# Moving the start-up clears of a DTW and mixture-of-experts kernel from GpSimd to VectorE

**Trace summary.** How to read it: one execution, slowest core, us unless ns; L and a number is a source line. 1 busy time by engine, 2 the same in 40 slices (tenths; PEclk the granted TensorE clock), 3 DMA queues, 4 the chain that set the end, 5 groups by cost and what they waited for, 6 DMA issues and landing times.

```text
span 889.1 us, 18697 instructions
## 1 busy us (share of the span) xinstructions
PE 669.3 (75%) x5073; PEld 552.6 (62%) x5074; DVE 633.0 (71%) x1969; ACT 444.1 (50%) x1057; POOL 284.2 (32%) x434
## 2 busy tenths in 40 slices
PE   0777766004888058883099999999999999999993
PEld 0666655002333027763079898988988999899983
DVE  3799957079977877998167777776776777777752
ACT  1788858616887253433044444444444444444440
POOL 5166635056624000777502112122122222122211
PEclk9999968556999578765589999999999999999997
DMA  3475683570004005576611111111111111111100
GB/s 111 136 201 172 188 195 61 78 252 13 16 16 136 2 28 190 169 229 209 207 47 42 38 50 49 48 48 48 48 32 48 48 48 49 49 53 51 34 9 1
DMA packets 74115, 76.59 MB, mean 86 GB/s; under 512 B 25722, under 2 KB 67647, under 8 KB 73792
## 3 DMA queue, kind: packets, MB, share of 16 engines
q1 hardware_dynamic: 64928, 50.39, 21.4%
q0 software_dynamic: 6944, 17.01, 5.5%
q10 hardware_dynamic: 2176, 8.39, 2.9%
HBM read 52.64 MB, written 23.70 MB: 86 GB/s over the span
## 4 chain that ended last, share of the span: by engine, by line
PE 52%; DVE 19%; POOL 10%; issue 7%; DMA 7%; ACT 2%; SPq 1%; POOLq 0%; DVEq 0%; ACTq 0%
PE bank L1293 8%; PE bank L1294 8%; PE bank L1295 8%; PE bank L1312 8%; PE bank L1310 8%; PE bank L1311 8%; POOL sorted_rows L511 7%; DVE work L927 4%; DMA w_mem<-in_x 3%; DVE work L851 3%; PE bank L1277 2%; POOL work L492 2%; DMA dist_rows<-w_mem 2%; DMA work<-dist_rows 1%; DVE work L876 1%
## 5 line engine op out<-in xcount | busy, mean ns | idle before, releaser
L707 ACT ACTIVATE work<-bank,b_s,relu_scale 128x256 f32<-128x256 f32 x312 | 159.0, 560 | 202.8 <-PE bank L1295 199.9
L520 POOL DMA_INDIRECT out<-work x78 | 86.3, 1106 | 355.9 <-DVE work L1133 335.3
L1293 PE MATMUL bank<-work,w_mem 128*128 128x256 f16 x624 | 171.1, 274 | 1.1 <-DVE work L1106 1.1
L1294 PE MATMUL bank<-work,w_mem 128*128 128x256 f16 x624 | 171.1, 274 | 0.0
L1295 PE MATMUL bank<-work,w_mem 128*128 128x256 f16 x624 | 171.0, 274 | 0.0
L1312 PE MATMUL bank<-w_mem 128*128 x624 | 170.1, 273 | 0.0
L1311 PE MATMUL bank<-w_mem 128*128 x624 | 170.1, 273 | 0.0
L1310 PE MATMUL bank<-w_mem 128*128 x624 | 170.1, 273 | 0.0
L1116 DVE CAST w_mem<-work 128x512 f16<-128x512 f32 x156 | 66.4, 425 | 117.2 <-ACT work L707 115.9
L1118 DVE TENSOR_TENSOR w_mem<-work,w_mem 128x512 f16<-128x512 f32 x156 | 108.0, 693 | 5.4
L1211 PE MATMUL bank<-w_mem,diag 128*128 128x512 f32 x128 | 70.3, 632 | 32.2 <-issue 19.3
(11 more groups left out here) (218 smaller groups left out, 1300.6 us busy)
## 6 DMA issues: line engine op xcount, KB each, us to landing
work<-sorted_rows SPq DMA_DIRECT2D x39, 260.0 KB, 2.7
w_mem<-in_x SPq DMA_DIRECT2D x32, 256.0 KB, 3.3
w_mem<-in_L_ffn_W ACTq DMA_DIRECT2D x8, 1024.0 KB, 6.8
w_mem<-in_L_ffn_W SPq DMA_DIRECT2D x8, 1024.0 KB, 10.5
work<-in_x SPq DMA_DIRECT2D x6, 1024.0 KB, 6.7
dist_rows<-w_mem SPq DMA_DIRECT2D x32, 78.2 KB
w_mem<-in_ctx SPq DMA_DIRECT2D x32, 77.0 KB
b_all<-in_ctx SPq DMA_DIRECT2D x8, 308.0 KB
```

Source lines behind the costliest of these rows:

```text
L520: gp.indirect_dma_start(out_rows, bass.IndirectOffsetOnAxis(ap=tile_in[:, q, t, C_ID:C_ID + 1].bitcast(I32), axis=0), y_o[:, q % OUTS, t, ...
L707: last = sc.activation(h_f[:, j, (c % 2) * TR:(c % 2 + 1) * TR], bank[1 + j][:, (c % 2) * TR:(c % 2 + 1) * TR], ACT.Relu, bias=b1_s[:, bas ...
L1293: te.matmul(to, hi, x_hi[:, u, d, :], start=(d == 0), stop=False)
L1294: te.matmul(to, hi, x_lo[:, u, d, :], start=False, stop=False)
```

**Starting point.**

| what | before |
|---|---|
| time, median of 3 (lowest, highest) | 890.46 us (888.46, 890.53) |
| the profiled execution: its own time, its span | 890.87 us, 889.1 us |
| mean granted TensorE clock | 0.881 of full speed |
| busy: TensorE, VectorE, ScalarE, GpSimd | 669.3, 633.0, 444.1, 284.2 us |
| DMA busy, tenths, in the first six of 40 equal slices (22.2 us each) | 3, 4, 7, 5, 6, 8 |
| first x transpose on TensorE | starts 21.53 us into the span |

**Task.**

```python
# x: 32 x 256 x 256, ctx: 32 x 77 x 256, 8 experts, D = 256, F = 1024, all f32
def align_one(small, large):                     # small = ctx[b], large = layernorm(x[b])
    Dm = sqrt(max(aa + bb - 2 * small @ large.T, 0))   # 77 x 256 distances
    R = dtw_cost(Dm)                                   # R[i,j] = Dm[i,j] + min(up, left, diag)
    i_idx, j_idx, valid = backtrack(R, 77, 256)        # the cheapest path, backwards
    return zeros(256, D).at[j_idx].add(small[i_idx] * valid)

def ffn(xt):                                     # top-1 of 8 experts for each token
    p = softmax(xt @ Wr + br); gate = max(p); e = argmax(p)
    xn = layernorm(xt) * ln_g + ln_b
    return (relu(xn @ W1[e] + b1[e]) @ W2[e] + b2[e]) * gate

x = x + vmap(align_one)(ctx, layernorm(x))
x = x + ffn(layernorm(x))
```

**Change tried.** VectorE makes `ones_f` and clears `c_t`, `norms`, `c_logits` and `dist` as its first five instructions. The identity's second half (an affine_select) follows the identity's memset on GpSimd directly and has a signal of its own. TensorE waits for `ones_f` before the sum over the router's weights and for the identity before its first transpose, and no longer for the rest of the constants. ScalarE and GpSimd wait for the clears only at the first deviation and at the first write of `dist`. GpSimd still makes all other constants and fills `cost`.

```diff
-        N_CONST = 13
+        N_CONST = 11
@@ gpsimd
             link(gp.memset(ident[:, :], 0.0))
+            gp.affine_select(out=ident[:, :], in_=ident[:, :], compare_op=ALU.not_equal, fill=1.0, base=0,
+                             pattern=[[-1, P]], channel_multiplier=1).then_inc(sig["ident_made"], 1)
             link(gp.memset(tri[:, :], 1.0))
             link(gp.memset(minus_h[:, :], 0.0))
             link(gp.memset(pad_rows[:, :], 0.0))
             gp.memset(ones_h[:, :], 1.0).then_inc(sig["const_made"], 1)
-            gp.memset(ones_f[:, :], 1.0).then_inc(sig["const_made"], 1)
             for k in range(2):
                 gp.iota(phi[:, k * P:(k + 1) * P], [[1 + k, P]], base=(127, 256)[k], **imprecise).then_inc(sig["const_made"], 1)
...
-            gp.affine_select(out=ident[:, :], in_=ident[:, :], compare_op=ALU.not_equal, fill=1.0, base=0,
-                             pattern=[[-1, P]], channel_multiplier=1).then_inc(sig["const_made"], 1)
-
...
-            gp.memset(c_t, 0.0).then_inc(sig["a_cleared"], 1)
-            gp.memset(norms, 0.0).then_inc(sig["a_cleared"], 1)
-            gp.memset(c_logits[:, :, :], 0.0).then_inc(sig["a_cleared"], 1)
-            gp.memset(dist, BIG).then_inc(sig["a_cleared"], 1)
             gp.memset(cost, BIG).then_inc(sig["cost_filled"], 1)
             pool.wait_ge(sig["const_made"], N_CONST)
-            pool.wait_ge(sig["a_cleared"], 4)
             pool.wait_ge(sig["cost_filled"], 1)
@@ gpsimd, finish_dist
+                if b == 0:
+                    pool.wait_ge(sig["a_cleared"], 4)
@@ scalar, deviations
+                if i * AR + q == 0:
+                    act.wait_ge(sig["a_cleared"], 4)
                 act.wait_ge(sig["var_ready"], i * AR + q + 1)
...
-            act.wait_ge(sig["a_cleared"], 4)
             pipeline(act, B, AR, [(1, deviations), (4, sum_norms), ...
@@ vector
             link = Chain(dve, sig["dve_chain"])
+            ve.memset(ones_f[:, :], 1.0).then_inc(sig["ones_made"], 1)
+            ve.memset(c_t, 0.0).then_inc(sig["a_cleared"], 1)
+            ve.memset(norms, 0.0).then_inc(sig["a_cleared"], 1)
+            ve.memset(c_logits[:, :, :], 0.0).then_inc(sig["a_cleared"], 1)
+            ve.memset(dist, BIG).then_inc(sig["a_cleared"], 1)
@@ vector, centre_router
-                    dve.wait_ge(sig["a_cleared"], 2)
+                    dve.wait_ge(sig["a_cleared"], 4)
                     dve.wait_ge(sig["wr_sum_done"], 1)
@@ tensor
-            pe.wait_ge(sig["const_made"], N_CONST)
-
-
+            pe.wait_ge(sig["ones_made"], 1)
             pe.wait_ge(sig["small_loaded"], 16 * 5)
             for c in range(KD):
                 last = te.matmul(bank[7][:, 0:E], ones_f[:, :], wr[:, c, :], start=(c == 0), stop=(c == KD - 1))
             last.then_inc(sig["wr_sum_done"], 1)
+            pe.wait_ge(sig["ident_made"], 1)
```

**Outcome.** About level: a run takes 0.31% less time than it did.

| what | before | after |
|---|---|---|
| time, median of 20 (lowest, highest) | 890.52 us (886.11, 893.73) | 887.18 us (883.92, 889.62) |
| ratio after / before, 95% interval | | 0.9969, 0.9954 to 0.9983 |
| the profiled execution: its own time, its span | 890.87, 889.1 us | 883.92, 882.2 us |
| busy: TensorE, VectorE, ScalarE, GpSimd | 669.3, 633.0, 444.1, 284.2 us | 663.6, 640.5, 444.6, 280.0 us |
| first x transpose on TensorE | 21.53 us | 12.36 us |

The kernel is faster by 0.31%, 1.5 to 4.1 us by the interval. The profiled execution after is the fastest of its 20, so the 7 us between the two profiled executions overstate the change.

What follows compares the result with a forecast made beforehand. The prediction took GpSimd to bound the kernel at the start. 9.5 to 12 us gained, less 2 to 4.6 given back, made about 7.5 us net, so 883 us, range 877 to 888.5 us.

Steps and rivals of the forecast that it cites:

- The clears fit into VectorE's idle time: Start of VectorE: five memsets, an estimated 2.15 us, fit nearly into its 3.29 us of idling for the first x.
- The identity stays behind the time without issue: GpSimd's start: if 9.20 us without issue precede the affine_select, identity at about 11.9 us, first x transpose 9.5 us earlier.
- What is given back at the start: DTW table's 4.64 us fill falls into the running pipeline; VectorE may stand for most of it: 2 to 4.6 us lost.
- head start: Start of the pipeline: first normalising some 12 us earlier, first x transpose 9.5 us earlier; 9.5 to 12 us gained.
- The lead at the start goes through to the end: Behind the start: the sum has no loss term there, so about 7.5 us net counts as the whole gain.
- The rival: Start: identity stays behind the 9.20 us wait, pipeline stands through whole fill, transfers take the rest: 893 us; slower given 0.07.

**Why the prediction was right in its direction and too large in its size.**

The forecast was 883 us, 7.5 us below the kernel before; measured were 887.18 against 890.52 us, 3.3 us, with 1.5 to 4.1 us by the interval. By the means of three traces after and two before, the end comes 4.7 us earlier.

**Main cause of the gain.** With the clears on VectorE, ScalarE's first work no longer waits for GpSimd: its table load starts at 6.58 us instead of 15.83, and the first normalising at 10.2 us instead of 20.8. With the clears moved and the identity left where it was, the ratio was 0.9933 and, in a second run beside the changed kernel on one chip, 0.9966, where the whole change had 0.9969. So the moved clears with the changed waits bring the gain, and none is shown for the identity's new place: with the identity put back it came 3.3 us later, but the second normalising then got through ahead of the fill of the DTW table, and the third product came 0.9 us earlier than in the changed kernel.

**The clears fit into VectorE's idle time: right.** Estimated were 2.15 us; the five memsets run from 0.88 to 3.39 us, ahead of the first x at 5.15 us. That x came 1.7 us later than before (3.42 us): the first 1 MB transfer of W1, which had waited for the clears, is now issued at 0.79 us instead of 15.37 and runs at the same time. That it delays x is read from the traces and was not tested.

**The identity stays behind the time without issue: right.** The prediction left open whether GpSimd's 9.20 us without issue would precede the affine_select too, and put the identity at 11.9 us then. They do (10.39 us), the identity is made at 11.65 us and the first x transpose starts at 12.36 us instead of 21.53. The Trainium skill, "GPSIMD Engine Reference", section 2.1 "Instruction dispatch", tells of code loaded at run time and puts about 6 us on the first call to a freshly loaded kernel. The waits in these traces are longer, 7.0 to 11.5 us, and no run here shows what fills them.

**What is given back at the start: about the size that was forecast, but only in part for its reason.** The prediction took 2 to 4.6 us off a head start of 9.5 to 12 us, for VectorE's stand during the fill. The head start was 10.1 us at the first normalising, and 6.3 us were left at the sixth, so 3.8 us went. (At the third the lead is only 4.1 us, but at the fourth it is 6.9.) The lead at TensorE's products shows where:

- 1.2 us went between the first normalising and the first product, where the lead is 8.9 us. TensorE's first work waits for the router's small inputs, which land only at 11.09 us, and for the identity at 11.65. The prediction looked at the identity and not at the inputs.
- 2.1 us went between the first product and the second. The second normalising fell whole into the fill and took 5.01 us instead of the 0.72 of the first; it ended at 19.26 us, just behind the fill's end at 18.80. That stretched the distance of the two products from 5.2 us to 7.3. VectorE had just stood 1.43 us for the sum over the router's weights; without that the normalising, at 14.25 us, would by estimate have come ahead of the fill, which begins at 14.15.
- 0.5 us went by the fourth product, nearly all of it in the one trace of three in which the third product took 2.01 us instead of 1.08.

The Trainium skill, "SBUF — State Buffer", section "SBUF: two separate sides", says that VectorE and GpSimd share a port pair as an exclusive lock: of a VectorE instruction in a two-port performance mode and a GpSimd instruction, the one that starts first has it for the whole instruction, and the other fully blocks. The trace agrees for tensor_scalar, which ended just behind the fill here (5.01 us) and in the kernel before (1.99 us); a reciprocal, a tensor_tensor and two bn_aggr ran during the fill of the kernel before in 0.17, 0.16 and 0.25 us. No run took the stand away and left all else as it was. With the fill moved ahead of the identity VectorE went through, but the identity came 3.8 us later, and the ratio was 0.9964; with the fill cut into 14 pieces VectorE stood through all of them, and the ratio was 0.9963.

TensorE's clock has a part in the start of both kernels. The kernel before runs its first two products at the lower level, 2.00 us each and about 5 us apart, until they take 1.08 us and come 3.1 us apart. With matmuls put ahead of them in that kernel the first product took 1.08 us, the sixth sequence came 2 us earlier, and the ratio was 0.9973.

**The lead at the start goes through to the end: the step that failed.** The prediction's sum holds nothing for what comes behind the start. Between the sixth and the 21st sequence 2.3 us more were lost, and the lead fell from 6.3 us to 4.0. VectorE sets the pace there, busy for 54.7 of 55.8 us before. By the means of the traces about 1.5 of the 2.3 us are longer waits for x (0.2 and 0.3 us before; 2.3, 1.5 and 1.3 after), and 0.8 are longer work of VectorE. The waits are for loads of x that are issued 1.5 to 2.4 us behind a 1 MB transfer of W1: in the first trace of each kernel the three of this stretch land 6.4, 5.8 and 6.6 us after their issue in the changed kernel, and 5.5, 5.4 and 3.9 us after it in the kernel before; the last of them differs clearly in all five traces. Why is open; no run took the transfers of W1 away.

**How 7.5 us became 3.3.** The head start was 10.1 us, where the middle of the forecast was 10.75; 3.8 us went at the start, where the middle was 3.3; and 1.6 us went between the sixth sequence and the end (2.3 lost, 0.7 regained), where the sum had nothing. That leaves the 4.7 us of the traces. The last 1.4 us lie between the traced executions and the medians of 20, and no cause is shown for them.

**The rival** held that the pipeline stands through the whole fill and that the transfers take back the rest, which gave 893 us. It had the right places, the stand and the transfers, but about half of the head start got through them.

**What stays open.** The mean of the traces (4.7 us) lies above the ratio's interval. Single executions of one kernel differ by more than that gap: the two of the kernel before end at 889.1 and 885.8 us, and between the 21st and the 32nd sequence, where the first loads of the DTW table run, they take 49.7 and 47.3 us, with 10.0 and 7.0 us of waits for x on VectorE (94 to 145 us). With matmuls put into the changed kernel the ratio was 0.9925 over six executions, while its trace shows no earlier sixth sequence (34.5 us); that is not explained.

**What to carry to other kernels.**

A wait at the start that lies on the chain is worth at most what the next bound leaves of it: list all of them (the first use of each small input, an engine's first instruction where it starts late, the longest instruction that then overlaps another engine's work) before taking the whole distance as gain. Follow the lead over several milestones of the pipeline, not only at the first one: here it was 10.1 us at the first sequence, 4.1 at the third, 6.9 at the fourth, 6.3 at the sixth, 4.0 at the 21st and 4.7 at the end, so a single one would have misled. Where executions of one kernel differ by 3 us, a difference of 3 us from one run is to be measured again on the same chip before it gets a cause.

**What the runs showed of the hardware.**

The time in which GpSimd issues nothing ahead of its first iota or affine_select went with that instruction, whichever it was, and was not a fixed length or a fixed end: 9.20, 10.39, 11.50 and 7.00 us in four orders of the same instructions (and 8.29 in a second execution of the first order). Cutting one memset of GpSimd into 14 back to back did not let VectorE's normalising in between: 5.55 us against 5.01. And in three traces of the changed kernel TensorE's third product took 1.08, 2.01 and 1.08 us, so whether its clock had risen from 1.2 to 2.4 GHz by then differed from execution to execution. Of VectorE's instructions that met the fill of the DTW table, tensor_scalar stood for it, also with two columns (1.99 us), while reciprocal and bn_aggr ran on (0.17 and 0.25 us).
